# An embedding tower: a tenth field matched for half of the samples, and later steps put elsewhere

**Profile.** The page is one execution under the profiler, slowest core; times in us unless marked ns, Lnnn a source line. Parts: engine busy times, 40 slices in busy tenths (PEclk is TensorE's granted clock), DMA queues, the critical chain, the costliest instruction groups (busy, mean ns, idle before and its releaser), DMA issues.

```text
span 108.2 us, 2477 instructions
## 1 busy us (share of the span) xinstructions
PE 97.5 (90%) x994; PEld 82.1 (76%) x994; DVE 70.7 (65%) x107; ACT 56.6 (52%) x112; POOL 69.6 (64%) x87
## 2 busy tenths in 40 slices
PE   3999969999999999995979997999993988997982
PEld 3698556868686867774869997998984966987981
DVE  0399699999999999999804994212276063177121
ACT  7258282949876784945063869321363223264210
POOL 2777678767777767777777767777767771045000
DMA  2899993659747999342234221122112221000000
GB/s 30 236 254 271 262 232 91 201 138 307 233 114 220 364 322 126 93 100 69 61 86 56 56 55 48 48 71 55 50 48 55 56 62 27 6 0 0 6 0 1
DMA packets 6991, 12.21 MB, mean 113 GB/s; under 512 B 3299, under 2 KB 4107, under 8 KB 6842
## 3 DMA queue, kind: packets, MB, share of 16 engines
q1 hardware_dynamic: 4804, 7.59, 25.7%
q0 software_dynamic: 2176, 4.46, 16.5%
HBM read 11.78 MB, written 0.00 MB: 109 GB/s over the span
## 4 chain that ended last, share of the span: by engine, by line
PE 77%; DVE 10%; ACT 6%; issue 4%; POOL 1%; POOLq 0%
PE acc L570 31%; PE wide L601 9%; PE acc L631 8%; PE bank L580 7%; PE wide L538 5%; PE bank L549 5%; DVE pairsT L494 5%; PE bank L653 4%; DVE folded L482 3%; DVE pairsT L488 2%; PE acc L616 2%; ACT embT L343 2%; PE bank L643 2%; PE wide L616 2%; PE bank L662 2%
## 5 line engine op out<-in xcount | busy, mean ns | idle before, releaser
L320 POOL DMA_INDIRECT rows<-tbl_in,idx x68 | 66.2, 973 | 21.9 <-issue 20.4
L435 DVE TENSOR_TENSOR mask<-wide,row_no 125x2048 fp32r<-125x2048 f32 (+1 forms) x18 | 35.6, 2016 | 2.3 <-PE wide L538 1.5
L570 PE MATMUL acc<-mask,hi 125*128 125x512 f32 x72 | 27.7, 401 | 2.2 <-ACT embT L385 1.3
L570 PE MATMUL acc<-mask,lo 125*128 125x512 f32 x72 | 27.0, 391 | 0.0
L570 PEld LDWEIGHTS acc<-mask,hi 125*128 125x128 f32 x72 | 13.4, 188 | 5.8 <-ACT embT L385 1.5
L601 PE MATMUL wide<-embT 128*64 128x54 f32 x512 | 15.6, 222 | 0.7 <-issue 0.7
L601 PEld LDWEIGHTS wide<-embT 128*64 128x64 f32 x512 | 15.2, 138 | 1.3 <-issue 1.2
L570 PEld LDWEIGHTS acc<-mask,lo 125*128 125x128 f32 x72 | 13.5, 188 | 2.6
L631 PE MATMUL acc<-pairsT,w_sb 128*128 128x128 f32 x96 | 11.4, 276 | 1.7 <-DVE pairsT L494 1.7
L343 ACT ACTIVATE embT<-bank 128x512 f32<-128x512 f32 (+3 forms) x18 | 10.2, 587 | 5.1 <-PE bank L580 5.1
L631 PEld LDWEIGHTS acc<-pairsT,w_sb 128*128 128x128 f32 x96 | 11.0, 192 | 1.9 <-issue 1.9
(11 more groups left out here) (43 smaller groups left out, 85.3 us busy)
## 6 DMA issues: line engine op xcount, KB each, us to landing
raw<-tbl_in SPq DMA_DIRECT2D x9, 448.0 KB
rows<-tbl_in,idx POOLq DMA_INDIRECT x68, 2.6
w_sb<-w1p_in SPq DMA_DIRECT2D x1, 1024.0 KB, 7.1
w_sb<-W_top_in SPq DMA_DIRECT2D x1, 512.0 KB
raw<-tbl_in SPq DMA_DIRECT2D x9, 52.0 KB
denseT<-dense_cols_in SPq DMA_DIRECT2D x1, 256.0 KB
w1a<-W_top_in SPq DMA_DIRECT2D x1, 256.0 KB, 4.2
w1b<-W_top_in SPq DMA_DIRECT2D x1, 256.0 KB, 4.7
```

The lines of the kernel that those rows point to most:

```text
L320: pool.indirect_dma_start(out=rows[:, t, n, :], out_offset=None, in_=tables[f], in_offset=bass.IndirectOffsetOnAxis(ap=idx[:, t, f:f + 1], ...
L435: nc.vector.tensor_tensor(mask[:, part[0]:part[-1] + 1, :], wide[0:TP, 2 * (m % 2), :][:, None, :].to_broadcast(shape), row_no[:, part[0]: ...
L570: last = nc.tensor.matmul(dst, part[t % 2][:, r * D:(r + 1) * D], mask[:, r, :], start=(n == 0), stop=(n == len(order) - 1))
```

**Timings so far.**

| | before |
|---|---|
| median of 3 runs | 110.14 us |
| profiled execution | 110.05 us |
| its span in the profile | 108.2 us |
| TensorE (matmuls) busy | 97.5 us, 90% |
| VectorE busy | 70.7 us, 65% |
| ScalarE busy | 56.6 us, 52% |
| GpSimd busy | 69.6 us, 64% |
| granted TensorE clock | 1.000 |

**Computes.**

```python
e = jnp.stack([tbl_f[ids[:, f]] for f in range(26)], axis=1)      # 512 samples, 26 fields, 128 numbers
sd = jnp.einsum('bfd,bd->bf', e, dense)
ss = jnp.einsum('bfd,bgd->bfg', e, e)
z = jnp.concatenate([dense, sd, ss[:, iu, ju]], axis=1)           # iu, ju: pairs of fields, 325
h = jnp.concatenate([z, dense], axis=1)                           # 607 columns
h = jnp.maximum(h @ W_top1 + b_top1, 0.0)                         # 607 x 512
h = jnp.maximum(h @ W_top2 + b_top2, 0.0)                         # 512 x 256
y = h @ W_top3                                                    # 256 x 1
```

**Modification.** Field 24 is gathered only for the samples of tiles 0 and 1, and matched for those of tiles 2 and 3, with masks and matmuls of 256 columns; that match comes first of ten. Gathers fall from 68 to 66. VectorE makes the first four masks of table 1 ahead of its `lo`, and TensorE takes the first four rows of table 0 first. The clearing of the spare columns of `embT` goes from VectorE to the beginning of ScalarE's work, and the sum `w1d` from the seventh match to the last. The steps behind the matches are ordered anew: layer 2 of tile 2 comes behind the last gram, layer 3 of tile 2 (a "side" form with a PSUM place of its own) behind layer 2 of tile 3, and the placing copies of tile 2 on VectorE are cut in two, with a layer-1 activation between them. Outside the last tile ScalarE makes 8 placing copies instead of 6 and VectorE 8 instead of 10. The six filling matmuls before the last layer 1 go.

```diff
@@ -24,12 +24,16 @@
 VOCAB = 1000
+HALF_FIELD = 24
 MATCHED = [0, 4, 7, 8, 10, 16, 18, 19, 22]
-GATHERED = [f for f in range(F) if f not in MATCHED]
-NM, NG = len(MATCHED), len(GATHERED)
+GATHERED = [f for f in range(F) if f not in MATCHED and f != HALF_FIELD] + [HALF_FIELD]
+MATCHES = [HALF_FIELD] + MATCHED
+NM, NG = len(MATCHES), len(GATHERED)
 NV = F + 1
 SLOT_VECTORS = [0] + [1 + f for f in MATCHED] + [1 + f for f in GATHERED]
-G0 = 1 + NM
+G0 = 1 + len(MATCHED)
+MATCH_SLOTS = [G0 + NG - 1] + list(range(1, G0))
+MATCH_COLS = [slice(B // 2, B)] + [slice(0, B)] * (NM - 1)
 SLOTS = 32
@@ -44,7 +48,7 @@
 DENSE_PLACES += [(k // 4, SLOTS * (k % 4) + NV, SPARE_ROWS) for k in range(MERGED)]
-GROUP_STARTS = [[0, 4, 8, 12, 15, NG]] * (TILES - 1) + [[0, 4, 8, 12, 15, 16, NG]]
+GROUP_STARTS = [[0, 4, 8, 12, 15, NG]] * 2 + [[0, 4, 8, 12, NG - 1], [0, 4, 8, 12, 14, 15, NG - 1]]
 GROUPS = [[list(range(i, j)) for i, j in zip(starts, starts[1:])] for starts in GROUP_STARTS]
@@ -52,7 +56,8 @@
 FIRST_FILLS, FILLS = 8, 26
-ACT_MOVES = [(s, x) for x in (2, 3) for s in range(4)][2:]
+ACT_MOVES = [(s, x) for x in (2, 3) for s in range(4)]
+SPLIT_TILE, BEFORE_RELU = 2, 4
 DVE_MOVES = [(s, x) for x in range(4) for s in range(4) if (s, x) not in ACT_MOVES]
...
@@ -187,18 +194,18 @@
 
-            take = 0 if m == 0 else 2 if m in (4, 8) else 1
+            take = 0 if m == 0 else 2 if m == 4 else 1
             steps += [("match", m, 0)] + ([("base", 0, 0)] if m == 2 else []) + early[:take]
...
         steps += [
-            ("gram", 0, 0), ("gram", 0, 1), ("gram", 1, 0), ("gram", 1, 1), ("fields", 2, 0), ("fields", 2, 1),
-            ("layer1", 0, 0), ("fields", 2, 2), ("layer1", 0, 1), ("fields", 2, 3), ("layer2", 0, 0), ("layer2", 0, 1),
-            ("fields", 2, 4), ("layer1", 1, 0), ("layer1", 1, 1), ("layer3", 0, 0), ("gram", 2, 0), ("gram", 2, 1),
-            ("layer2", 1, 0), ("layer2", 1, 1), ("layer1", 2, 0), ("layer1", 2, 1), ("fields", 3, 0), ("fields", 3, 1),
-            ("layer3", 1, 0), ("fields", 3, 2), ("layer2", 2, 0), ("layer2", 2, 1), ("fields", 3, 3), ("fields", 3, 4),
-            ("fields", 3, 5), ("gram", 3, 0), ("gram", 3, 1), ("layer3", 2, 0), ("layer1", 3, 0), ("layer1", 3, 1),
-            ("layer2", 3, 0), ("layer2", 3, 1), ("layer3", 3, 0)]
+            ("gram", 0, 0), ("gram", 0, 1), ("fields", 2, 0), ("gram", 1, 0), ("gram", 1, 1), ("fields", 2, 1),
+            ("layer1", 0, 0), ("layer1", 0, 1), ("fields", 2, 2), ("layer2", 0, 0), ("layer2", 0, 1), ("fields", 2, 3),
+            ("layer1", 1, 0), ("layer3", 0, 0), ("gram", 2, 0), ("gram", 2, 1), ("layer1", 1, 1),
+            ("rest of moves", 2, 0), ("layer2", 1, 0), ("layer2", 1, 1), ("layer1", 2, 0), ("layer1", 2, 1),
+            ("layer3", 1, 0), ("fields", 3, 0), ("fields", 3, 1), ("fields", 3, 2), ("fields", 3, 3), ("fields", 3, 4),
+            ("fields", 3, 5), ("gram", 3, 0), ("gram", 3, 1), ("layer2", 2, 0), ("layer2", 2, 1), ("layer1", 3, 0),
+            ("layer1", 3, 1), ("layer2", 3, 0), ("layer2", 3, 1), ("side layer3", 2, 0), ("layer3", 3, 0)]
         BANK = ("fields", "layer2", "layer3")
@@ -251,6 +258,10 @@
 
+        def side_out():
+
+            return wide[0:1, 2, 0:P]
+
         def wait_last_layer1(eng, o):
...
@@ -348,19 +360,21 @@
                     act.wait_ge(act_mask_ready, m)
-                nc.scalar.activation(distance[:, :], wide[0:TP, 2 * (m % 2) + 1, :], ACT.Abs,
+                nc.scalar.activation(distance[:, MATCH_COLS[m]], wide[0:TP, 2 * (m % 2) + 1, MATCH_COLS[m]], ACT.Abs,
                                      bias=minus_row[:, ROWS - 1:ROWS]).then_inc(distance_ready, 1)
...
                 act.wait_ge(distance_ready, m + 1)
-                nc.scalar.activation(mask[:, ROWS - 1, :], distance[:, :], ACT.Relu, scale=-1.0,
+                nc.scalar.activation(mask[:, ROWS - 1, MATCH_COLS[m]], distance[:, MATCH_COLS[m]], ACT.Relu, scale=-1.0,
                                      bias=1.0).then_inc(act_mask_ready, 1)
...
                                  ACT.Copy).then_inc(pick_ready, 1)
+            nc.scalar.activation(embT[:, :, NV:SLOTS], ident[:, 0:SLOTS - NV][:, None, :].to_broadcast([P, B, SLOTS - NV]),
+                                 ACT.Copy, scale=0.0).then_inc(spare_ready, 1)
             act.wait_ge(row_no_ready, 1)
@@ -382,7 +396,8 @@
                         split(t + 2)
-                    nc.scalar.activation(embT[:, :, 1 + t], acc[t % 2][:, :, :].rearrange("p o b -> p (o b)"),
+                    nc.scalar.activation(embT[:, MATCH_COLS[t], MATCH_SLOTS[t]],
+                                         acc[t % 2][:, :, :].rearrange("p o b -> p (o b)")[:, MATCH_COLS[t]],
                                          ACT.Copy).then_inc(match_moved, 1)
@@ -417,10 +432,14 @@
                     last.then_inc(h1_moved[0], 1)
+                elif kind == "side layer3":
+                    act.wait_ge(side_full, 1)
+                    nc.scalar.activation(by_column(y[:, t * P:(t + 1) * P]), side_out().rearrange(
+                        "o (g v j) -> o g v j", j=NJ, v=PAIR), ACT.Copy).then_inc(side_moved, 1)
                 elif kind == "layer2" and k == 0:
...
                     wait_bank_full(act, step)
-                    nc.scalar.activation(h2[:, 0, :], bank[:, n % 2, 0:P], ACT.Relu,
+                    nc.scalar.activation(h2[t % 2][:, 0, :], bank[:, n % 2, 0:P], ACT.Relu,
                                          bias=b2_sb[:, 0:1]).then_inc(bank_moved[n % 2], 1)
@@ -431,9 +450,10 @@
                         dve.wait_ge(mask_used, (m - 1) * ROWS + part[-1] + 1)
-                    shape = [TP, len(part), B]
-                    nc.vector.tensor_tensor(mask[:, part[0]:part[-1] + 1, :],
-                                            wide[0:TP, 2 * (m % 2), :][:, None, :].to_broadcast(shape),
+                    cols = MATCH_COLS[m]
+                    shape = [TP, len(part), cols.stop - cols.start]
+                    nc.vector.tensor_tensor(mask[:, part[0]:part[-1] + 1, cols],
+                                            wide[0:TP, 2 * (m % 2), cols][:, None, :].to_broadcast(shape),
                                             row_no[:, part[0]:part[-1] + 1][:, :, None].to_broadcast(shape),
@@ -462,11 +482,11 @@
 
+                        early_parts = 1 if t == 0 else 0
+                        masks(t + 1, MASK_PARTS[:early_parts])
                         split(t + 1)
-                        masks(t + 1)
+                        masks(t + 1, MASK_PARTS[early_parts:])
                     else:
-                        nc.vector.memset(embT[:, :, NV:SLOTS], 0.0).then_inc(spare_ready, 1)
-                    if t == NM - 3:
                         dve.wait_ge(w1_in, 32)
@@ -489,10 +509,16 @@
                         dve.wait_ge(fold_done, QUARTERS * (t + 1))
-                        for s, x in DVE_MOVES:
+                        for s, x in DVE_MOVES[:BEFORE_RELU] if t == SPLIT_TILE else DVE_MOVES:
                             dst, src = placed(t, s, x)
                             last = nc.vector.tensor_copy(dst, src)
-                        last.then_inc(dve_placed, 1)
+                        if t != SPLIT_TILE:
+                            last.then_inc(dve_placed, 1)
+                elif kind == "rest of moves":
+                    for s, x in DVE_MOVES[BEFORE_RELU:]:
+                        dst, src = placed(t, s, x)
+                        last = nc.vector.tensor_copy(dst, src)
+                    last.then_inc(dve_placed, 1)
                 elif kind == "layer1" and t == TILES - 1:
@@ -509,7 +535,7 @@
                     wait_bank_full(dve, step)
-                    nc.vector.tensor_scalar(h2[:, 1, :], bank[:, n % 2, 0:P], b2_sb[:, 1:2], 0.0, ALU.add,
+                    nc.vector.tensor_scalar(h2[t % 2][:, 1, :], bank[:, n % 2, 0:P], b2_sb[:, 1:2], 0.0, ALU.add,
                                             ALU.max).then_inc(bank_moved[n % 2], 1)
@@ -535,7 +561,7 @@
                 for i in range(2):
-                    last = nc.tensor.matmul(wide[:, 2 * (m % 2) + i, :], pick[:, m, :], ids_r[:, :],
+                    last = nc.tensor.matmul(wide[:, 2 * (m % 2) + i, MATCH_COLS[m]], pick[:, m, :], ids_r[:, MATCH_COLS[m]],
                                             start=True, stop=True)
@@ -553,12 +579,12 @@
                         pe.wait_ge(match_moved, t - 1)
-                    dst = acc[t % 2][:, :, :].rearrange("p o b -> p (o b)")
+                    dst = acc[t % 2][:, :, :].rearrange("p o b -> p (o b)")[:, MATCH_COLS[t]]
                     pe.wait_ge(hi_ready, t + 1)
...
                     if t == 0:
-                        order.sort(key=lambda x: x[1] is lo)
+                        order.sort(key=lambda x: (x[0] not in MASK_PARTS[0], x[1] is lo))
                     for n, (r, part) in enumerate(order):
@@ -567,7 +593,7 @@
                             pe.wait_ge(act_mask_ready, t + 1)
```

(23 more changed lines are left out.)

**Predicted.** VectorE and TensorE were taken as nearly full during the matches, and TensorE, no longer the gathers, as setting the last gram: 4.2 - 2.1 - 0.3 - 1.7 = +0.1 us, tail unchanged, so 110.2 us, range 108.6 to 111.8.

**Effect.** Slower: a run takes 2.6% more time than it did.

| | before | after |
|---|---|---|
| median | 110.15 us | 114.41 us (112.76 to 116.15, 8 runs) |
| ratio, disturbed runs left out | 1 | 1.0259 (1.0208 to 1.0310) |
| profiled execution, span | 110.05, 108.2 us | 116.15, 114.3 us |
| granted TensorE clock | 1.000 | 0.970 |
| ScalarE, VectorE busy | 56.6, 70.7 us | 63.4, 69.9 us |

The profiled execution is the slowest of the eight of the changed kernel: two had a clock of 1.000 throughout and took 112.76 and 113.20 us, the others had means of 0.985 or 0.970, and the profiled one, 0.970, had two stretches at 0.50, so the profile shows more than the ratio counts.

The account below looks back on a forecast made before the run.

Parts of the forecast that it names:

- less some slack from the sum of the W1 rows leaving the loop: Up to the first gram: moving the sum out of the match loop trims the 5.17 - 0.7 us delay to about 4.2.
- The half match placed first costs nearly a full table: During the matches: it displaces a full table, 5.17 - 0.7 us less some slack, so the first gram starts about 4.2 us later.
- the rival that only the amount of work counts: Follow-up's rival, half match last: place makes no difference from the whole change, 112.8 to 113.5 us undisturbed; no chance given.
- The new order gives back 4.1 us: Up to the last gram: layer 2 of tile 2 leaves (2.1 us), two transposes go (0.3), better filling perhaps 1.7.
- the tail is unchanged: Behind the last gram: layer 2 of tile 2 fits the placements' wait, layer 3 the wait for the last h2.
- Faster by less idle time: Matches to last gram: nearly no idle time, tables nearer 5.0 than 5.17 us, 108.4 us; faster by over 1% 0.30.

**Why the prediction was wrong.**

**The main cause.** The forecast was 110.2 us and the measured median 114.41. What it missed is the move of the small sum `w1d` from the seventh match to the last. SyncE's 14 small transfers wait for that sum, and now they are issued until the second gram is under way. TensorE then starts only three to five matmul instructions in 0.69 us, from 65.3 us to just behind the last of the transfers. With the sum alone put two matches earlier, the changed kernel took 111.88 us (110.82 to 112.57), 2.5 us under the whole change, all four runs below all eight of the whole change, and just above the upper end of the forecast range, 111.8. With the sum alone moved behind the last match, the kernel of before took 116.44 us against 110.38; some 1.6 us of that lay in its profile ahead of the matches, where nothing was changed. Compared at four marks of the traces (us; each start as the chain of waits has it):

| | before | sum put back | whole change |
|---|---|---|---|
| first gram starts | 55.16 | 59.66 | 60.52 |
| layer 1 of tile 0 starts | (other work between) | 68.64 | 74.02 |
| last gram starts | 93.07 | 93.68 | 99.03 |
| last copy starts | 106.37 | 106.99 | 112.33 |

Between the whole change and the kernel with the sum put back lie 0.86 us before the first gram and 13.50 - 8.98 = 4.52 us up to layer 1 of tile 0; from there to the end both need the same (25.0 and 13.3 us). Of the 0.86 us, 0.70 came in the first two matches, ahead of the late sum: the masks of the second match end at 16.13 against 15.43, since the half match's 16 instructions took 2.65 us against 1.93, both at a granted clock of 1.00. Why isn't shown. Of the 4.52 us, part is the low clock behind the stall: a kernel with the stall but the clock at 1.000 (half match last) needs 11.50 us for the same work, so the stall is worth about 2.5 us and the low clock about 2.0. The fastest runs of the two kernels compared, both at full clock, lie 112.76 - 110.82 = 1.9 us apart.

**The failed step** is "less some slack from the sum of the W1 rows leaving the loop", a term that could only make the first gram earlier. The sum, 0.68 us long in the profile before, was counted only as VectorE work that leaves a full engine; the transfers that wait for it weren't followed. The last of them was issued by 56.25 us before, 1.1 us behind the start of the first gram, and by 67.24, 6.7 us behind it, after the change. The other two large terms, the half match and the new order, came out about as forecast (below), so the sum's late place is what the forecast lacked.

**The half match placed first costs nearly a full table: right.** The forecast was 4.2 us for the first gram; at full clock it was 59.66 - 55.16 = 4.5, and 4.3 with the late sum and the old order. The forecast took a full table, 5.17 us, less a head start of 0.7 us of the second match's masks. They ended at 15.43 against 15.90, 0.47 us earlier, and from there to the first gram it took 44.23 us against 39.26, 4.97 more, so the mechanism holds. Against the rival that only the amount of work counts, the place was tested: with the half match last and all else the same, the sum's late place too, the kernel took 111.49 us, ratio 1.003 to before against 1.026 for the whole change. With the half match undone and the new order kept it took 111.20 us, ratio 1.001. So the half match in first place is needed for the loss as well: the new order gives back about 4 us, which covers either loss more or less, but not both.

**The new order gives back 4.1 us: nearly right in sum, partly by luck.** From first to last gram the kernel before needed 37.91 us, and the kernel with the sum put back 34.02, so 3.9. The forecast had 2.4 us of TensorE's work leave and 1.7 us of its idle time go; measured over these stretches its busy time fell by 34.79 - 33.04 = 1.75 us and its idle time from 3.12 to 0.98, by 2.1, two misses that partly cancel. With the old order of the later steps, the half match first and the sum late, the kernel took 117.24 us. The last gram then starts 4.5 - 3.9 = 0.6 us late with the sum put back (forecast 0.1), and the tail is unchanged, 13.30 us before and 13.31 with the sum put back: right.

**Faster by less idle time** (the case of 108.4 us) came in no run with the half match; the lowest was 110.82 us. Both its conditions were nearly met there: of the idle time 0.98 us were left, and VectorE took 5.0 us for each table. But it took 5.0 us in the kernel before too (its masks start at 16.94, 21.94 and 26.94 us), so that pace was no gain.

**What stays open.** How the 2.6% divide between half match and sum isn't fixed by ratios alone: with the sum put back the ratio was 1.018 (1.011 to 1.025), and its interval touches that of the whole change, 1.021 to 1.031. The intermediate step of the stall isn't shown either. The profile names no releaser, and in 64.8 to 68.4 us the queue of instructions moved one packet. Nor is it shown why TensorE runs at full rate beside the same transfers for 3 to 6 us first, or why the stall is short in some kernels: with the gap at the second match filled, full rate was back 0.9 us before the last transfer was issued. The Trainium skill ("Runtime: NRT & Kernel Launch", Instruction fetch mechanics) says that an engine's sequencer fetches its instructions over a DMA queue of its own, mostly hidden; here TensorE starts few instructions while SyncE issues small transfers, but no run shows whether the fetch is what they hold up.

**What to carry to other kernels.**

A small operation that other engines' transfers wait for is priced by when those transfers go out, not by its own length: follow its semaphore to the last consumer before moving it. In this kernel many small transfers did no visible harm beside work with long instructions (matches, 0.23 us each), and did beside a stream of 256 short ones (0.03 us each). Extra work put into the start-up wait is free only if the work that stood there before isn't pushed out into the full stretch behind it; by the ratios the same half table cost 2.3 points less as the last of its row than as the first, and up to the first gram 1.9 us less at full clock.

**What the runs showed of the hardware.**

- During SyncE's issue of transfers of about 10 KB, 0.70 us apart, TensorE ran the first 3 to 6 us of 54-column matmuls at full rate (128 instructions in 3.9 us) and then stalled, with nothing named as the releaser. In the whole change it started three to five instructions for each transfer. The stall showed in the profiles of all six kernels with the late sum, with 0.4 us of idle time (gap at the second match filled) to 1.3 us, and not where the sum is early. In four of the six full rate came back with the end of the transfers, in two 0.9 and 1.4 us before it.
- The granted clock fell to 0.50 for about 3 us behind such a stall in three of the six profiles; in the whole change TensorE was busy for 1.00 of 2.00 us in the stall. That doesn't suffice: with the half match last it was busy for 1.08 of 2.00 us and the clock stayed at 1.000. The kernel before had a mean of at least 0.998 in every run beside the experiments; of the changed kernel six of eight had 0.985 or 0.970.
